# Window attention: units of a quarter row of all four strips, sums divided from PSUM, a reordered first chain, and products that nobody reads

### Which function is being tuned?

```python
def _L0_conv_ref(x, ...):                  # x is _gn(x): 32 groups of one channel, per image
    B, H, W, C = x.shape                   # 16, 56, 56, 32
    w, s, h = (7, 3, 4)
    d = C // h
    bias = rel_bias_table[...].reshape(L, L, h).transpose(2, 0, 1)      # L = 49
    xs = jnp.roll(x, (-s, -s), axis=(1, 2))
    xw = ...                               # windows of 49 tokens, 8 x 8 windows of an image
    q, k, v = (xw @ qkv_weight.T + qkv_bias) ...
    q = q * d ** (-0.5)
    attn = softmax(einsum('nhqd,nhkd->nhqk', q, k) + bias + mask, axis=-1)
    out = einsum('nhqk,nhkd->nhqd', attn, v) @ proj_weight.T + proj_bias
    return jnp.roll(out, (s, s), axis=(1, 2))

x = x + _L0_conv_ref(_gn(x), ...)
t = x as tokens
t = t + _L1_attn_ref(_ln_t(t), ...)
t = t + _L1_ffn_ref(_ln_t(t), ...)
```

### Which lines change?

- Units: a unit is now two windows (a quarter row) of all four strips; the number of score, transposition and value products stays. `attend` has 16 products of 32 columns of sums as before, but the four strips follow each other, and the denominators come from 8 more products (98 columns wide) with a constant mask.
- `ps_o` has two banks (the second bank of `ps_qk` is given up, so keys wait for the eviction of queries). VectorE takes the reciprocal and the quotient straight from PSUM, 98 columns a unit. The ScalarE copies, `o_sum` and `o_den` are gone, and `o_row` has two buffers.
- The bias tile shrinks from 8 to 2 windows for each kind of row and is built with one GpSimd instruction instead of four; the four copies that filled the mask half of `v_mask` are gone. The masked values are two VectorE instructions of 512 columns for each half row instead of four of 256.
- The first chain: both moments in one average product, variance in one instruction, the square root on ScalarE ahead of the bias transpositions, the weights of keys and their evictions split between engines, the first queries issued after one half of the normed row, other weights later.
- `unread`: products of a constant tile, that nobody reads: 4 of 512 columns ahead of x, 5 of 128 before the first queries, 6 of 128 before the first scores, and 3 of 128 in each of the units 0 and 1.

```diff
@@ units, attend
-        UNITS = NROW * STRIPS
+        UNITS = NROW * QUARTERS_ROW
...
+                if u >= 2:
+                    pe.wait_ge(norm_done, u - 1)
+                bank = ps_o[u % 2]
+                for i in range(QWIN):
                     for hp in range(2):
-                        for image in range(2):
-                            end = pe.matmul(ps_o[image * 2 * C:(image + 1) * 2 * C, i * L:(i + 1) * L],
-                                            v_mask[:, 2 * pair + image, 2 * (half * NWIN // 2 + i) + hp, :],
-                                            prob_t[:, b % 2, 2 * i + hp, image * L:(image + 1) * L], start=hp == 0, stop=hp == 1)
+                        for pair in range(HALVES):
+                            for image in range(IMAGES):
+                                at = 2 * pair + image
+                                pe.matmul(bank[strip(at), i * L:(i + 1) * L], v_heads[:, QWIN * b + i, hp, at, :],
+                                          prob_t[:, u % 2, 2 * (QWIN * pair + i) + hp, image * L:(image + 1) * L], start=hp == 0, stop=hp == 1)
+                for hp in range(2):
+                    for pair in range(HALVES):
+                        both = prob_t[:, u % 2, 2 * QWIN * pair:2 * QWIN * (pair + 1), :].rearrange("p (i h) t -> p i h t", h=2)[:, :, hp]
+                        for image in range(IMAGES):
+                            end = pe.matmul(bank[strip(2 * pair + image), QROW:2 * QROW], vmask[:, hp * C:(hp + 1) * C],
+                                            both[:, :, image * L:(image + 1) * L], start=hp == 0, stop=hp == 1)
                 end.then_inc(o_mm, 1)
@@ TensorE, start and loop
+            def unread(count, cols):
+                for _ in range(count):
+                    pe.matmul(ps_t[:, 1, 0:cols], warm[:, 0:128], warm[:, 0:cols], start=True, stop=True)
+
+            pe.wait_ge(warm_set, 1)
+            unread(4, 512)
+            pe.wait_ge(ld_m, 16)
+            pe.wait_ge(half_st, 1)
+            pe.matmul(ps_v[:, 0:2], average, half_moments[:], start=True, stop=True).then_inc(avg_mm, 1)
             pe.wait_ge(ld_b, 16)
...
+            unread(5, 128)
+            queries(0)
+            keys(0)
+            pe.wait_ge(bt_cp, 1)
+            pe.transpose(ps_o[0][0:P2, 2 * P2:3 * P2], bias_t[:, 0], rev)
+            pe.transpose(ps_o[0][0:P2, 3 * P2:4 * P2], bias_t[:, 1], rev).then_inc(bt_mm, 1)
+            pe.wait_ge(wp_set, 1)
+            pe.wait_ge(mean_done, 1)
+            pe.matmul(ps_v[:, 2:3], w_p[:], b_stage[:, 2:3], start=True, stop=True).then_inc(bv_mm, 1)
+            unread(6, 128)
...
                 if u < UNITS:
                     scores(u)
+                if u < 2:
+                    unread(3, 128)
@@ ScalarE
+            act.wait_ge(st_done, 2)
+            act.activation(std[:], var[:], ACT.Sqrt, bias=eps[:]).then_inc(std_done, 1)
...
-                    for image in range(2):
-                        s = slice((2 * pair + image) * C, (2 * pair + image + 1) * C)
-                        src = image * 2 * C
-                        act.copy(o_den[n % 2][s, cols], ps_o[src + C:src + 2 * C, 0:ROW // 2]).then_inc(o_ev, 1)
-                        act.copy(o_sum[n % 2][s, cols], ps_o[src:src + C, 0:ROW // 2]).then_inc(o_ev, 1)
@@ GpSimd
-            for v, (r0, r1, c0, c1) in enumerate(((0, 1, 0, e), (0, 1, e, NWIN), (1, 2, 0, e), (1, 2, e, NWIN))):
-                dims = [P2, c1 - c0, 2, P2]
-                pool.tensor_tensor(bias[:, r0, c0:c1], bias_one[:, None].broadcast_to(dims),
-                                   mask[:, v, None, None, :].broadcast_to(dims), ALU.add).then_inc(bias_done, 1)
-
-            for b in range(STRIPS):
-                v = v_mask[:, b].rearrange("p (w h) c -> p w h c", h=2)[:, :, :, C:2 * C]
-                pool.tensor_copy(v, vmask.rearrange("p (h c) -> p h c", h=2)[:, None].broadcast_to([P2, NWIN, 2, C])).then_inc(heads_set, 1)
+            dims = [P2, 4, 2, P2]
+            pool.tensor_tensor(bias[:].rearrange("p r c h t -> p (r c) h t"), bias_one[:, None].broadcast_to(dims),
+                               mask[:, :, None, :].broadcast_to(dims), ALU.add).then_inc(bias_done, 1)
@@ VectorE
-            def invert(n, half):
-                dve.wait_ge(o_ev, 4 * (STRIPS * n + 3 + half))
-                cols = slice(half * ROW // 2, (half + 1) * ROW // 2)
-                dve.reciprocal(o_rec[:, cols], o_den[n % 2][:, cols]).then_inc(rc_done, 1)
+            def divide(u):
+                n, b = divmod(u, QUARTERS_ROW)
+                dve.wait_ge(o_mm, u + 1)
+                dve.reciprocal(o_rec[u % 2][:], ps_o[u % 2][:, QROW:2 * QROW]).then_inc(rc_done, 1)
+                dve.wait_ge(rc_done, u + 1)
+                if b == 0 and n >= 2:
+                    dve.wait_ge(p_mm, n - 1)
+                dve.tensor_tensor(o_row[n % 2][:, b * QROW:(b + 1) * QROW], ps_o[u % 2][:, 0:QROW], o_rec[u % 2][:], ALU.mult).then_inc(norm_done, 1)
```

More of the change, by code:

```diff
@@ L119, in window_attention @@
         XG = 4
+        QUARTERS_ROW = 4
+        QWIN = NWIN // QUARTERS_ROW
+        QROW = QWIN * L
         w_pack = sb("a_w_pack", [128, 4 * C + 4])
@@ L137, in window_attention @@
         bias_one = sb("a_bias_one", [P2, 2, P2])
-        bias = sb("a_bias", [P2, 2, NWIN, 2, P2])
+        bias = sb("a_bias", [P2, 2, 2, 2, P2])
         x_cm = sb("a_x_cm", [128, HROWS, HW])
@@ new lines, in _, with queries @@
+            pe.matmul(ps_v[:, 0:2], average, half_moments[:], start=True, stop=True).then_inc(avg_mm, 1)
+            pe.wait_ge(ld_b, 16)
+            pe.transpose(ps_o[0][0:P2, 0:P2], bias_rev[:, 0], ident[0:P2, 0:P2])
+            pe.transpose(ps_o[0][0:P2, P2:2 * P2], bias_rev[:, 1], ident[0:P2, 0:P2]).then_inc(bt_mm, 1)
+            def queries(n):
+                pe.wait_ge(xn_done, 2 * n + 1)
+                if n == 0:
+                    pe.wait_ge(wq_set, 1)
+                elif n == 1:
+                    pe.wait_ge(q_done, 2)
+                else:
+                    pe.wait_ge(k_done, HEADS * (n - 1))
+                pe.matmul(ps_qk[:, 0:ROW], w_q[:], xn[n % 2][:, :, 0, :], start=True, stop=True).then_inc(q_mm, 1)
@@ new lines, in keys @@
+            def keys(n):
+                if n:
+                    pe.wait_ge(q_done, 2 * n + 2)
+                else:
+                    pe.wait_ge(wk_set, 1)
+                out = ps_qk if n else ps_o[1]
+                pe.matmul(out[:, 0:ROW], w_k[:], xn[n % 2][:, :, 0, :], start=True, stop=True).then_inc(k_mm, 1)
+            def scores(u):
+                n, b = divmod(u, QUARTERS_ROW)
+                if b == 0 and n == 0:
+                    pe.wait_ge(q_done, 2)
+                    pe.wait_ge(k_first, HEADS)
+                elif b == 0:
+                    pe.wait_ge(k_done, HEADS * n)
@@ L279, in scores @@
                 if u:
                     pe.wait_ge(add_done, u)
[L281 to L287, removed]
+                for i in range(QWIN):
+                    for pair in range(HALVES):
+                        s = slice(2 * pair * C, 2 * (pair + 1) * C)
+                        end = pe.matmul(ps_s[0:P2, pair, i * 2 * P2:(i + 1) * 2 * P2],
+                                        q_pair[n % 2][s, QWIN * b + i].rearrange("p i l -> p (i l)"),
+                                        k_heads[n % 2][s, QWIN * b + i].rearrange("p h l -> p (h l)"), start=True, stop=True)
@@ L331, in project @@
                     pe.wait_ge(x1_done, n)
[L332 to L336, removed]
+                pe.matmul(ps_v[:, 0:ROW], w_p[:], o_row[n % 2][:], start=True, stop=True).then_inc(p_mm, 1)
+            unread(5, 128)
[8 more added lines that the diff above has]
+            unread(6, 128)
             for u in range(UNITS + 2):
-                n, b = divmod(u, STRIPS)
+                n, b = divmod(u, QUARTERS_ROW)
                 if u >= 2:
@@ L346, in _ @@
                 if u >= 2:
+                    if u == 2:
+                        pe.wait_ge(bt_cp, 2)
                     attend(u - 2)
+                if u < UNITS and b == 0 and n < NROW - 1:
+                    queries(n + 1)
                 if u < UNITS and b == 1 and n < NROW - 1:
-                    queries_keys(n + 1)
-                if b == 0 and n >= 2:
-                    project(n - 2)
+                    keys(n + 1)
+                if u < UNITS and b == 3 and n:
+                    project(n - 1)
             project(NROW - 1)
@@ L411, in _ @@
-            act.wait_ge(w_ready, 6)
-            queries_keys(0, range(2))
+            act.wait_ge(eps_set, 1)
+            act.wait_ge(st_done, 2)
+            act.activation(std[:], var[:], ACT.Sqrt, bias=eps[:]).then_inc(std_done, 1)
+            act.wait_ge(ld_w, 16)
+            act.wait_ge(zeroed, 2)
+            for b in range(STRIPS):
+                end = act.copy(w_k[strip(b), strip(b)], w_stage[strip(b), 1, :])
+            end.then_inc(wk_set, 1)
+            act.wait_ge(bt_mm, 1)
```

(118 more changed lines are left out.)

153 lines of the change are left out of this document (51 added, 102 removed).

### What does the profiler show before the change?

How to read it: one execution, slowest core, us unless ns; L and a number is a source line. 1 busy time by engine, 2 the same in 40 slices (tenths; PEclk the granted TensorE clock), 3 DMA queues, 4 the chain that set the end, 5 groups by cost and what they waited for, 6 DMA issues and landing times. The chain is left out here.

```text
span 526.4 us, 8184 instructions; the slowest of 8 cores (511.0 to 526.4 us)
## 1 busy us (share of the span) xinstructions
PE 416.3 (79%) x3218; PEld 218.0 (41%) x3218; DVE 394.5 (75%) x473; ACT 339.0 (64%) x622; POOL 68.4 (13%) x59
## 2 busy tenths in 40 slices
PE   1379999995278997999899999989999998502686
PEld 0157877773162344145433333323333333401363
DVE  3855757363665997699789999989899999585162
ACT  1119868345478994999688887877878786013511
POOL 1544233120043000000000000000000000273000
PEclk9999988555566555555599999999999999655556
DMA  4000000000000000000000000000100000100001
GB/s 155 0 0 3 2 1 1 1 0 1 0 1 1 0 1 1 1 1 2 0 1 1 1 2 1 1 1 1 32 1 2 1 2 1 31 0 1 0 1 62
DMA packets 2155, 4.21 MB, mean 8 GB/s; under 512 B 595, under 2 KB 1349, under 8 KB 2118
## 3 DMA queue, kind: packets, MB, share of 16 engines
q1 hardware_dynamic: 1558, 2.84, 1.7%
q10 hardware_dynamic: 560, 0.86, 0.6%
HBM read 2.04 MB, written 0.82 MB: 5 GB/s over the span
## 5 line engine op out<-in xcount | busy, mean ns | idle before, releaser
L1103 DVE SCALAR_TENSOR_TENSOR b_wid<-b_prob 128x3136 f16<-128x3136 f32 (+1 forms) x50 | 169.5, 3420 | 8.4 <-ACT b_prob L1037 8.2
L889 PE MATMUL b_ps_p<-right,left 99*128 99x392 f16 (+7 forms) x413 | 117.0, 396 | 11.6 <-ACT b_prob L1037 7.4
L1037 ACT ACTIVATE b_prob<-b_ps_p 128x784 f32<-128x784 f32 x138 | 108.6, 828 | 22.9 <-PE b_ps_p L889 22.8
L836 DVE TENSOR_TENSOR b_e_sum<-b_wid,b_e_sum 128x704 f32<-128x704 f32 (+11 forms) x98 | 81.5, 874 | 15.4 <-ACT b_wid L1029 10.8
L889 PEld LDWEIGHTS b_ps_p<-right,left 99*128 99x128 f16 (+2 forms) x413 | 36.9, 114 | 72.1 <-ACT b_prob L1037 34.9
L1029 ACT ACTIVATE b_wid<-b_ps_p 128x704 f32<-128x704 f32 (+9 forms) x65 | 53.9, 879 | 5.0 <-PE b_ps_p L889 4.5
L889 PE MATMUL b_ps_r<-right,left 99*128 99x392 f16 (+9 forms) x137 | 46.4, 429 | 1.9 <-ACT b_prob L1037 1.8
L1363 POOL TENSOR_TENSOR t<-t,late_sb 128x1600 f32<-128x1600 f32 x1 | 3.6, 3560 | 292.6 <-SPq L1173 292.6
L939 PE MATMUL b_ps_r<-b_prob,b_u_sc 128*32 128x392 f32 (+1 forms) x400 | 38.9, 500 | 1.0 <-ACT b_prob L1037 1.0
L939 PE MATMUL b_ps_y<-b_prob,b_u_sc 128*32 128x392 f32 (+1 forms) x400 | 39.4, 511 | 0.0
L561 DVE TENSOR_TENSOR a_prob<-a_ps_s,a_bias 98x784 f32<-98x784 f32 x16 | 15.5, 966 | 31.6 <-PE a_ps_s L285 31.6
(11 more groups left out here) (291 smaller groups left out, 605.7 us busy)
## 6 DMA issues: line engine op xcount, KB each, us to landing
a_x_cm<-x SPq DMA_DIRECT2D x1, 784.0 KB, 6.4
y_cm<-y_out SPq DMA_DIRECT2D x6, 98.0 KB, 2.3
w_sb<-w SPq DMA_DIRECT2D x2, 256.0 KB
out<-d_o_all SPq DMA_DIRECT2D x1, 512.0 KB, 2.7
pack<-c_pack ACTq DMA_DIRECT2D x1, 505.0 KB, 8.2
out<-d_o_all SPq DMA_DIRECT2D x1, 288.0 KB, 3.0
y_cm<-y_out ACTq DMA_DIRECT2D x2, 98.0 KB, 3.0
right<-b_r_row SPq DMA_DIRECT2D x6, 6.2 KB
```

The costliest lines, as they stand in the source:

```text
L836: eng.tensor_tensor(total, new, total, ALU.add).then_inc(added, 1)
L889: end = pe.matmul(out[:, a, :], left[i][0:rows, t * 128:t * 128 + m], right[i][0:rows, n0 + a * h:n0 + (a + 1) * h], start=True, stop=True)
L1037: act.activation(prob[n % P_BUFS][0:m, c * GR:(c + 1) * GR].rearrange("p (a n) -> p a n", a=2), ring[ring_of(JOB["p", n, c])][0:m, :, 0:CH ...
L1103: dve.scalar_tensor_tensor(wid[n % W_BUFS][0:m], p, PSCALE * C1 / C2, p, ALU.add, ALU.mult, accum_out=w_sum[0:m, n:n + 1]).then_inc(w_done, 1)
```

### How long did it take before?

| | us |
|---|---|
| time, median of three runs | 531.23 |
| span of the profiled execution, slowest core (core 5) | 526.4 |
| spans of the eight cores | 511.0 to 526.4 |
| window attention, from the start to the last unit's values product, core 5 | about 125 |
| TensorE busy over the span | 416.3 (79%) |
| VectorE busy | 394.5 (75%) |
| ScalarE busy | 339.0 (64%) |
| GpSimd busy | 68.4 (13%) |
| ScalarE, copies of sums and denominators out of `ps_o` (L437, L438, x64) | 20.1 |
| VectorE, reciprocals and divisions (L583, L589, x12) | 13.5 |

### What happened to the run time?

Change in run time: -8.1%.

| | before | after |
|---|---|---|
| time, median of four runs, same chip | 531.31 us (530.96 to 531.51) | 487.19 us (486.92 to 487.65) |
| ratio, 95% interval | | 0.9187 (0.9148 to 0.9226) |
| span of the profiled execution, slowest core | 526.4 us (core 5) | 485.1 us (core 4) |
| spans of the eight cores | 511.0 to 526.4 | 482.1 to 485.1 |
| first bias added / last bias added | 31.19 / 113.14 us | 20.16 / 78.10 us |

What follows compares the result with a forecast made beforehand. It took TensorE to bound the slowest core in the units, behind a serial chain. Terms of -11 - 2.5 - 1 - 2 + 3.5 = -13, plus about 3 us of waits, gave 531.2 - 16 = 515 us, range 503 to 524.

Steps and rivals of the forecast that it cites:

- The first chain: Serial work from x's arrival to the first scores and bias: reordered, with statistics done near 9.5 us, it saves 11 us.
- ScalarE's copies: Copies in the units, 20.1 us, mostly beside TensorE: removing them saves only waits and the last row's end, 2 us.
- the value products: 23.8 us over 16 units: half the weight columns but half as many products again, about even, 0 to 2 us saved.
- waits that it named no row for: Waits in the loop that go with fewer engines in it: 3 us or so more saved.
- The unread products: Products issued ahead of x should bring TensorE to full speed for the first units: 2 to 3 us more saved.
- The divisions: Divisions on VectorE cost little more than now, and VectorE has slack; no separate size given.
- The low clock: Denser TensorE work brings the fall to 1.2 GHz earlier, one more unit at that clock: 3.5 us given back.

### Why was the prediction wrong in size?

The direction was right; the forecast was 515 us (503 to 524), the time 487.19. The main cause of the 44.1 us is four things, each measured by itself. Value products of 32 instead of 64 columns, with which no core is held at a low clock to the end of the units: 13.2 us (interval 6 to 18), done alone on the kernel before. ScalarE's copies gone: up to 11.3 us, put back alone. The first chain, through which the first bias comes 11.0 us earlier: 9.3 us for a start put off so that the first bias came 9.3 us later. Score products side by side: up to 8.0 us, made serial alone. The forecast had the third, priced the value products at 1 us and the copies at 2 (with 3 more for waits that it named no row for), and had nothing for the score products.

- **The first chain, 11 us saved: right.** The first bias was added at 20.16 us instead of 31.19. With the start of the new kernel put off so that the first bias came 9.3 us later, the time grew by 9.3 us, so this lies on the path one for one. Of the 12.1 us saved from the arrival of x to the first bias, 10.0 lie between the moments and the reciprocal root: 12.1 us before, 2.1 after. There a square of one column took 2.40 us beside GpSimd's work on the bias, where the instruction in its place takes 0.21 us, and eight copies of weights, 5.8 us of VectorE, stood ahead of the reading of the variance. By the Trainium skill, "SBUF — State Buffer", section "Who interferes with whom", a VectorE instruction with two SBUF inputs contends with a GpSimd instruction that reads SBUF; the trace agrees with it for the square and again for a quotient of two SBUF operands, 0.26 us alone and 0.99 beside GpSimd's subtraction.
- **The unread products, 2 to 3 us: not borne out.** Without them the kernel took 489.53 us, 2.3 more than the new kernel took on another chip, but only 1.0 more than a like kernel on the same chip, and the profiled executions have the last bias 0.4 us later after the arrival of x. The first two groups of scores do run at full speed with them, 0.91 us instead of 1.63; little of that reaches the end of the units.
- **The score products: missing from the sum.** The prediction took their number as all that counts and did not see that a unit of all four strips has two products on partitions 0 to 63 and two on 64 to 127, where a unit before had all four on the same half. They now overlap: 0.91 us a group instead of 1.57 at the same clock. With a wait between the two halves the group took 1.86 us and the kernel 495.18, 8.0 more; 0.29 us of each group is the wait, so this is an upper figure. By the Trainium skill, "TensorE: Matmul & The Clock Gate", section "Part 3: Packing small matmuls — row/col tiling", products on distinct row groups of the array run concurrently; the trace agrees, with starts 7 ns apart in the records of single instructions. Swapping the two loops, so that one half's products come first, left the group at 0.92 us and the time at 488.49, 1.3 us more on another chip: the overlap hangs on the halves, not on alternating them.
- **ScalarE's copies, 2 us: the term that was mis-sized.** "They lie mostly beside TensorE" was read off busy shares. Before, ScalarE was busy 9.19 of 10 us at 80 to 90 us, more than TensorE's 8.85; and once TensorE is faster, ScalarE would have been the limit. With the copies put back the new kernel took 498.44 us, 11.3 more, and a row of four units 17.0 us instead of 15.2. In that run VectorE divides from SBUF, which costs it 5 us more than from PSUM where GpSimd holds the quotients up; the kernel before did not have that, so 11.3 us is an upper figure for the copies themselves.
- **The divisions, "it has slack": wrong.** In the stretch at 80 to 90 us that the prediction read, VectorE was busy 9.83 of 10 us, more than any other engine. In the kernel after, where it is busy 9.73 and 9.83 of 10, it sets the pace.
- **The value products, 0 to 2 us: wrong twice.** At the upper clock a unit's group fell from 1.14 to 0.89 us, 4 us over 16 units. And it was with the wide ones that the kernel before had a core far behind the others: with nothing changed there but each 64-column product split in two of 32, it took 517.47 us instead of 530.62, and no core over 516.1.
- **The low clock, 3.5 us given back: wrong in sign, and the step that failed.** The prediction took from one core's rows (0.95 at 80 us, 0.50 at 100) that dense work brings the clock down inside the units, and that an earlier start would bring it down earlier and cost one more slow unit. It did not draw on the other cores: core 0 had the upper clock to its last bias and a span of 511.0 us against 526.4. In the kept execution two cores of eight had the fall that lasts. In each of the 21 executions of the kernel before that ran beside the experiments, one to five cores took 523 us or more, and the slowest core is what is measured. In the kernel after, the clock did fall earlier, at 81 to 86 us on every core, where three cores of the kernel before kept the upper clock to 104 us or more, but by then the units were done: all cores stand at 2.4 GHz from 34 us until the last bias is added, at 78.1 us at the latest, and the 11.4 us between the slowest core and the median of its die became 0.5. What the prediction took for the clock's course on the chip was that of the slowest core alone.

What the parts give: 26.5 us came back when serial score products, the copies, the later start and no unread products were put back together (513.65 us); alone they are 30.9, so they hide one another in part. The narrow value products took 13.2 us off the kernel before. That is 39.7 of 44.1 us from two sides; the other 4 us lie in what was not tried apart (two banks for the outputs, the smaller bias tile, the masked values in two instructions) or in the spread between chips, up to 2.8 us for the kernel before. Why the wide value products go with a clock that falls for good on some cores and the narrow ones don't stays open. The narrow ones are also 4 us less of TensorE's work over the units, and no run changes the width alone.

### What carries over to other kernels?

Before sizing a change to small products, ask on which halves or quarters of the array each of them stands: the same number of products in a unit went from 1.57 to 0.91 us because its operands lay on two halves of the partitions. On a chip of eight cores look at all cores before reading a clock off the slowest: where the slowest core is 11 us above the median, as here, look for what it alone suffers. And an engine that is busy 9 of 10 us beside the bottleneck is the next bottleneck; removing its work is worth what it would have held back after the change, not what it holds back now. An experiment that puts such work back should be checked for what else it adds, as here 5 us of VectorE with the copies and 0.29 us of waiting a unit with the serial scores.

### What did the runs show of the hardware?

- Two score products on different halves of the partitions overlap even when the program issues the two of one half first: the group of four took 0.92 us in that order, 0.91 alternating, and 1.57 with all four on one half.
- The same 64-column product split in two of 32 columns, twice the instructions (1024 for 512), took 0.90 us a group of TensorE for 1.14 at the same clock.
- TensorE's clock fell to 1.2 GHz inside the units, at 89 us, and stayed there with TensorE busy 10.0 of 10 us on two cores of eight in the kept execution of the kernel before, while three others had no fall between 40 us and their last bias; with the narrow value products the falls that came lasted 3 to 10 us.
- Products that nobody reads brought the first two groups of scores from 1.63 to 0.91 us. Behind those ahead of x the granted clock fell again on all eight cores, and rose before the first scores.
- The granted clock in the windows does not show every slow stretch: it reads 1.00 at 20 to 30 us on core 5 of the kernel before, where a group of scores took 2.90 us against 1.57 later.
- A quotient of 128x98 elements took 0.26 us with one operand in PSUM, all 16 times, beside GpSimd's subtraction too (at 66.34 us, the subtraction running from 65.71 to 67.22); with both in SBUF it took 0.26 us, or 0.99 beside the subtraction.
